# Expert weights in transfers of two units: a graph layer and mixture-of-experts kernel on one core

## The chip, the cores and the metric

The kernel runs on one core of a Trainium2 chip. The metric is the device time of one execution in microseconds. Lower is better. Engines are named as in the profile: PE (TensorE), DVE (VectorE), ACT (ScalarE), POOL (GpSimd) and SP (SyncE, the queue that issues most transfers).

## What is computed

625 nodes with 512 features pass through four residual blocks: a relational graph layer, a grouped mixture of small feed-forward experts, two mean-aggregation graph convolutions, and a feed-forward layer with 8 experts of which each node uses two. The change touches the weights of the last block:

```
def _L1_ffn_ref(x, ln_g, ln_b, w_r, b_r, W1, b1, W2, b2):      # 8 experts, hidden 2048, top 2
    h = (x - mu) * jax.lax.rsqrt(var + LN_EPS) * ln_g + ln_b
    logits = jnp.einsum('btd,ed->bte', h, w_r) + b_r
    topk_vals, topk_idx = jax.lax.top_k(logits, K)
    gates = jax.nn.softmax(topk_vals, axis=-1)
    hid = jax.nn.gelu(jnp.einsum('nd,edf->nef', hf, W1) + b1, approximate=False)
    expert_stack = jnp.einsum('nef,efd->ned', hid, W2) + b2
    mixed = jnp.sum(gathered * gates_flat[:, :, None], axis=1)
    return x + mixed
```

## The kernel before

Each float32 operand is split into a high part (`float32r`) and the rest, the low part, and each product is made of three matmuls. A weight **unit** is 128 partitions by 1024 floats, 512 KB. 36 static units (`STATIC`) serve the first three blocks, in a ring of four buffers `raw` (`RING`).

The last block works by **items**. A node's row is scattered by POOL into `xg_rows`, once for each of its two experts, in slots of 256 rows for one expert; each slot is one item. An item is wide (two tiles of 128 rows) or narrow (one), as many rows as it holds. Which expert serves an item, and how many items there are, is worked out on the chip. The loop over the items (`Fori(0, n_items)`) is written once on each engine. An item uses 16 units (`PER_ITEM`) in the order `ORDER`: eight of the first layer (`h`) and eight of the second (`o`). They run through eight slots (`DEEP`): slots 0 to 3 are `raw`, 4 and 5 lie in the tile `HB`, 6 and 7 in `U`, which earlier blocks used for other things. Their split parts lie in eight more slots (`wsp` and a part of `BIG`).

A unit goes through these steps, with one counter for each:

- SP loads unit m + 8 into its slot when the low part of unit m has been made (L360 and L361: `even_lo` for even units, `odd_lo` for odd ones). At the ninth unit it also issues the load of the next item's rows (L365, L366).
- ACT (`hi_item`) waits for the landing (`item_raw`) and copies the high part (L443). It does this for unit m + 8 in step m, behind the gelu of that step (L643).
- POOL makes the low part of even units (L395), DVE that of odd ones (L973).
- PE (`item`) waits for the low part and uses both parts eight steps after the copy. Before the last four units of an item it transposes the rows of the next (`gather`, L918).

Ahead of the loop SP loads units 0 to 3 of the first item (L340), each when the static unit in its buffer has been split, then 4 and 5 into `HB` once the items are known, then 6 and 7 into `U` once five matmuls (L902) that read from `U` are done (both L347). It then waits for the scattered rows and loads those of item 0 (L353). POOL issues its ten scatters (L414) between the low parts of units 3 and 4.

Of the kernel before, what the change touches and what calls it, by code (L numbers as in the profile page):

```python
# [48 lines left out]
STATIC = 36  # L49
PER_ITEM = 16  # L50
RING = 4
DEEP = 8
# [37 lines left out]
def gnn_moe(nc, x_in, ids_in, ntype_in, rows_in, wstat, wmoe, gate_in, b1_0, b2_0, glnb_in,  # L90
            rb_in, b1_1, b2_1, out):
    with ExitStack() as ctx:
        def sb(name, shape, dt=F32):
            return ctx.enter_context(nc.sbuf_tensor(name, shape, dt))
# [3 lines left out]
        def sem(name):  # L98
            if name not in sems:
                sems[name] = ctx.enter_context(nc.semaphore(name))  # L100
            return sems[name]
# [3 lines left out]
        U = sb("U", [128, NT, D])  # L105
        Z = sb("Z", [128, NT, D])
        HB = sb("HB", [128, NT, D])
        rows_all = sb("rows", [128, 6, D])
        rows = rows_all[0:TP, :, :]
        raw = sb("raw", [128, RING, HU])  # L110
# [83 lines left out]
        def split_slot(k, part):  # L194

            n = k % DEEP
            return wsp[:, n, part, :] if n < RING else more[:, n - RING, part, :]

        def raw_slot(k):

            n = k % DEEP
            if n < RING:
                return raw[:, n, :]
            return (HB if n < RING + 2 else U)[:, 2 * (n % 2):2 * (n % 2) + 2, :].rearrange("p a n -> p (a n)")
# [50 lines left out]
        b2_in, b2_hi = sem("b2_landed"), sem("b2_hi")  # L255
        raw_in = [sem(f"raw_landed{i}") for i in range(RING)]
        weight_hi, weight_lo = sem("weight_hi"), sem("weight_lo")
        item_raw = [sem(f"item_raw_landed{i}") for i in range(DEEP)]
        item_hi, even_lo, odd_lo = sem("item_weight_hi"), sem("item_even_weight_lo"), sem("item_odd_weight_lo")
        work_full, work_drained = sem("work_full"), sem("work_drained")  # L260
        acc_full, acc_drained = sem("acc_full"), sem("acc_drained")
# [43 lines left out]
        @block.sync  # L305
        def _(sp):
            def rows_load(dst0, src0, n, sem_):
                sp.dma_start(rows_all[:, dst0:dst0 + n, :].rearrange("p r n -> p (r n)"),
                             rows_in[src0:src0 + n, :].rearrange("(a r) n -> a (r n)", a=1).partition_broadcast(128)
                             .rearrange("p a n -> p (a n)")).then_inc(sem_, 16)  # L310

            for (j0, j1), sem_ in zip(XPARTS, x_in_s):
                for p0, p1 in PSPLIT:
                    sp.dma_start(X[p0:p1, j0:j1, :], x_in[p0:p1, j0:j1, :]).then_inc(sem_, 16)
            for n in range(STATIC):
                if n == 20:
                    sp.wait_ge(rows_free, 1)
                    rows_load(0, 6, 6, rows_in_s[1])
                    for part in range(3):
                        sp.dma_start(b2f[32 * part:32 * part + 32, :], b2_0).then_inc(b2_in, 16)  # L320
                    sp.wait_ge(blank_ready, 1)
                    for to, sem_ in ((xg_rows, xg_blank), (og_rows, og_in)):
                        sp.dma_start(to.rearrange("(t p) n -> p t n", p=128),
                                     blank.unsqueeze(1).to_broadcast([128, to.shape[0] // 128, D])
                                     ).then_inc(sem_, 16)
                if n >= RING:
                    sp.wait_ge(weight_lo, n - RING + 1)
                sp.dma_start(raw[:, n % RING, :], wstat[n]).then_inc(raw_in[n % RING], 16)
                if n == 1:
                    rows_load(0, 0, 3, rows_in_s[0])  # L330
                if n == 3:
                    for p0, p1 in PSPLIT:
                        sp.dma_start(ids[p0:p1, :, :], ids_in[p0:p1, :, :]).then_inc(ids_in_s, 16)
                    rows_load(3, 3, 3, self_rows_in)

            sp.wait_ge(rows_free, 2)
            rows_load(0, 12, 6, rows_in_s[2])
            for k in range(RING):
                sp.wait_ge(weight_lo, STATIC - RING + k + 1)
                sp.dma_start(raw_slot(k), wmoe[0, k]).then_inc(item_raw[k], 16)  # L340
            sp.wait_ge(rows_free, 3)
            rows_load(0, 18, 2, rows_in_s[3])
            sp.wait_ge(items_ready, 1)
            for k in range(RING, DEEP):
                if k == RING + 2:
                    sp.wait_ge(acc_full, ACC["FB"] + NT)
                sp.dma_start(raw_slot(k), wmoe[0, k]).then_inc(item_raw[k], 16)  # L347

            def item_rows(i):
                return xg_rows[bass.ds(i * SLOTS, SLOTS), :].rearrange("(h p) n -> p h n", p=128)  # L350

            sp.wait_ge(xg_sent, 32 * NT)
            sp.dma_start(xg, item_rows(0)).then_inc(xg_in, 16)  # L353
            n_items = sp.value_load(items[0:1, NI + 1:NI + 2], min_val=1, max_val=NI)
            with sp.Fori(0, n_items) as i:
                here = sp.value_load(items[0:1, bass.ds(i, 1)], min_val=0, max_val=NX - 1)
                after = sp.value_load(items[0:1, bass.ds(i + 1, 1)], min_val=0, max_val=NX - 1)
                for m in range(PER_ITEM):
                    k = m + DEEP
                    sp.wait_ge((even_lo, odd_lo)[m % 2], i * 8 + (m // 2 + 1))  # L360
                    sp.dma_start(raw_slot(k),  # L361
                                 wmoe[bass.ds(here if k < PER_ITEM else after, 1), k % PER_ITEM]
                                 .rearrange("a p n -> (a p) n")).then_inc(item_raw[k % DEEP], 16)
                    if m == DEEP:
                        sp.wait_ge(xt_full, i * 2 + 2)  # L365
                        sp.dma_start(xg, item_rows(i + 1)).then_inc(xg_in, 16)  # L366
            for j in range(NT):
                sp.wait_ge(x_done, j + 1)
                sp.dma_start(out[:, j, :], X[:, j, :]).then_inc(out_done, 16)
            sp.wait_ge(out_done, 16 * NT)  # L370
# [63 lines left out]
        def _(act):  # L434
# [7 lines left out]
            def copy(dst, src, sem_):  # L442
                act.activation(dst, src, ACT.Copy).then_inc(sem_, 1)  # L443
# [11 lines left out]

            def hi_item(i, k):

                act.wait_ge(item_raw[k % DEEP], i * 32 + 16 * (k // DEEP + 1))
                copy(split_slot(k, 0), raw_slot(k), item_hi)

            def norm(name):
# [83 lines left out]
            for k in range(2):  # L545
                act.wait_ge(work_full, WORK["GT"] + k + 1)
                a, b = PARTS[k]
# [65 lines left out]
            for k in range(RING):  # L613
                hi_item(0, k)
# [8 lines left out]
            for k in range(RING, DEEP):  # L623
                hi_item(0, k)
# [11 lines left out]
            with act.Fori(0, n_items) as i:  # L636
                e = act.value_load(items[0:1, bass.ds(i, 1)], min_val=0, max_val=NX - 1)
                for m, (kind, q) in enumerate(ORDER):
                    if kind == "h":
                        act.wait_ge(h_full, i * 8 + (q + 1))  # L640
                        for f in range(2):
                            b = halves(2 + q % 4)[:, f, :]
                            ins = act.activation(b, b, ACT.Gelu, bias=b1e[:, bass.ds(e * 16 + (2 * q + f), 1)])  # L643
                        ins.then_inc(gelu_done, 1)
                    else:
                        act.wait_ge(o_used, i * 8 + (q + 1))
                    if m == PER_ITEM - 1:
                        act.wait_ge(og_in, i * 16 + 16)
                        act.activation(ysf[:, 0, :], ps[0][:, :], ACT.Copy)
                        copy(ysf[:, 1, :], ps[1][:, :], ys_done)  # L650
                    hi_item(i, m + DEEP)
                    if (kind, q) == ("h", 7):
                        gathered(i * 2 + 2)
                act.wait_ge(ys_done, i + 2)
                act.dma_start(og_rows[bass.ds(i * SLOTS, SLOTS), :].rearrange("(h p) n -> p h n", p=128),
                              ysf).then_inc(og_in, 16)
# [995 lines left out]
```

## Time and profile before

| | |
|---|---|
| time, median of 3 runs | 1118.9 us (1113.99 to 1122.57) |
| time of the profiled execution | 1121.38 us |
| its span | 1119.5 us |
| busy: PE, DVE, ACT, POOL | 909.8, 710.5, 444.7, 328.2 us |
| mean granted clock of PE | 0.886 |
| transfers of expert units | 152 of 512 KB, median 4.5 us to landing |

The span is the time between the first and the last instruction. The time of the execution is a little longer. A busy engine isn't the same as an engine that sets the end: the chain of work that ended last, followed back from the last instruction, shows which work did. The granted clock is a share of full speed, 2.4 GHz; 0.5 is 1.2 GHz.

### The profile page before, as it was taken

The numbers are of one execution on the slowest core, as the hardware profiler recorded it, in microseconds if no ns is written. First come the engines' busy times: TensorE is split into PE (matmuls) and PEld (weight loads), VectorE is DVE, ScalarE is ACT, GpSimd is POOL, SyncE is SP. The second block draws the span as 40 slices with busy tenths as digits, with TensorE's granted clock in tenths as the row PEclk, the third lists the DMA queues.
The fourth block names the chain that finished last, engine by engine and source line by source line (L and its number), as shares of the span: only waits on it lengthen the run. The fifth ranks groups of instructions, "written<-read, shape, count | busy, mean of one in ns | idle before, by whom it ended". The sixth has DMA issues, their size and how long they took to land.

```text
span 1119.5 us, 16924 instructions
## 1 busy us (share of the span) xinstructions
PE 909.8 (81%) x5505; PEld 791.7 (71%) x5506; DVE 710.5 (63%) x1316; ACT 444.7 (40%) x753; POOL 328.2 (29%) x159
## 2 busy tenths in 40 slices
PE   3969897999778998739588160999999999999980
PEld 2747796888568885539377130998899999989970
DVE  7892587775687676893664870485375585555582
ACT  2221486543213431131120401475365675646660
POOL 4232200000001554220300145254254464443454
PEclk9989898999798997969899555699699999999995
DMA  7221200000495331120200016585466686656554
GB/s 233 72 76 38 76 0 1 1 1 1 170 364 156 102 99 57 37 95 1 94 1 1 0 44 212 194 275 197 154 204 244 208 286 217 225 187 219 181 181 138
DMA packets 48650, 141.02 MB, mean 126 GB/s; under 512 B 7769, under 2 KB 8150, under 8 KB 48350
## 3 DMA queue, kind: packets, MB, share of 16 engines
q1 hardware_dynamic: 38354, 125.17, 32.5%
q10 hardware_dynamic: 5772, 10.12, 2.7%
q0 software_dynamic: 4480, 5.14, 1.7%
q8 instruction: 27, 0.44, 0.2%
q14 instruction: 17, 0.14, 0.0%
HBM read 118.65 MB, written 21.75 MB: 125 GB/s over the span
## 4 chain that ended last, share of the span: by engine, by line
PE 62%; DVE 16%; issue 9%; POOL 5%; DMA 3%; ACT 2%; DVEq 1%; ACTq 0%; POOLq 0%; SPq 0%
PE bank L682 50%; PE bank L773 7%; DVE stats L980 2%; POOL BIG L395 2%; POOL wsp L395 2%; DVE HB L1391 1%; DVE Z L1025 1%; PE bank L700 1%; DVE BIG L973 1%; DMA U<-in_wmoe 1%; DVE HB L1128 1%; POOL BIG L428 1%; PE bank L902 1%; DMA BIG<-og_rows,slot 1%; PE bank L837 1%
## 5 line engine op out<-in xcount | busy, mean ns | idle before, releaser
L682 PE MATMUL bank<-BIG 128*128 128x512 f32 (+5 forms) x1443 | 247.6, 332 | 0.0
L682 PEld LDWEIGHTS bank<-BIG 128*128 128x128 f32 (+2 forms) x1443 | 218.8, 193 | 24.3
L391 POOL TENSOR_TENSOR wsp<-raw,wsp 128x1024 fp32r<-128x1024 f32 x36 | 90.7, 2537 | 443.9 <-ACT wsp L443 443.9
L395 POOL TENSOR_TENSOR wsp<-raw,wsp 128x1024 fp32r<-128x1024 f32 x40 | 96.5, 2415 | 216.7 <-ACT wsp L443 130.5
L682 PE MATMUL bank<-wsp,BIG 128*125 128x512 f32 (+1 forms) x612 | 156.2, 406 | 4.6 <-DVE BIG L973 3.4
L682 PEld LDWEIGHTS bank<-BIG,wsp 128*128 128x128 f32 x1080 | 142.7, 208 | 9.8 <-issue 7.8
L682 PE MATMUL bank<-BIG,wsp 128*128 128x256 f32 (+1 forms) x1080 | 142.9, 296 | 6.9 <-issue 6.9
L443 ACT ACTIVATE wsp<-raw 128x1024 fp32r<-128x1024 f32 x112 | 115.0, 1055 | 76.1 <-PE bank L682 73.9
L682 PEld LDWEIGHTS bank<-wsp,BIG 128*125 128x125 f32 (+1 forms) x612 | 115.1, 192 | 33.1 <-issue 5.3
L682 PE MATMUL bank<-wsp,XT 128*125 128x512 f32 x480 | 116.5, 405 | 5.0 <-issue 3.2
L682 PEld LDWEIGHTS bank<-wsp,XT 128*125 128x125 f32 x480 | 91.7, 192 | 29.3 <-issue 4.2
L773 PE MATMUL bank<-U,Z 125*125 125x189 f16 (+1 forms) x980 | 88.5, 255 | 14.1 <-DVE U L1240 8.9
L773 PEld LDWEIGHTS bank<-U,Z 125*125 125x125 f16 x980 | 86.3, 142 | 16.6 <-DVE U L1240 10.2
L1583 DVE CAST BIG<-bank 128x512 fp32r<-128x512 f32 x72 | 49.4, 687 | 75.5 <-ACT bank L643 75.5
L643 ACT ACTIVATE bank<-bank,b1e 128x256 f32<-128x256 f32 x144 | 58.4, 444 | 92.9 <-PE bank L682 92.7
L1235 DVE TENSOR_SCALAR Z<-Z 125x626 f16<-125x626 f16 x196 | 72.4, 393 | 33.6 <-PE bank L773 31.1
L973 DVE TENSOR_TENSOR BIG<-bank,BIG 128x512 fp32r<-128x512 f32 (+2 forms) x109 | 71.4, 665 | 27.3 <-ACT BIG L443 24.6
L973 DVE TENSOR_TENSOR wsp<-raw,wsp 128x1024 fp32r<-128x1024 f32 x36 | 64.9, 1802 | 25.4 <-ACT wsp L443 25.1
L443 ACT ACTIVATE BIG<-HB 128x1024 fp32r<-128x1024 f32 (+2 forms) x54 | 47.4, 885 | 80.0 <-DVE HB L1431 54.1
L443 ACT ACTIVATE BIG<-U 128x1024 fp32r<-128x1024 f32 (+1 forms) x63 | 55.2, 889 | 55.9 <-DVE U L1142 33.1
L973 DVE TENSOR_TENSOR BIG<-U,BIG 125x512 fp32r<-125x512 f32 (+1 forms) x43 | 50.6, 1183 | 41.5 <-ACT BIG L443 41.5
L700 PE MATMUL bank<-ident,U 125*128 125x125 f32 x80 | 18.2, 407 | 60.2 <-DVE U L1000 37.2
(208 smaller groups left out, 1078.7 us busy)
## 6 DMA issues: line engine op xcount, KB each, us to landing
raw<-in_wmoe SPq DMA_DIRECT2D x76, 512.0 KB, 4.5
HB<-in_wmoe SPq DMA_DIRECT2D x38, 512.0 KB, 4.5
U<-in_wmoe SPq DMA_DIRECT2D x38, 512.0 KB, 4.6
raw<-in_wstat SPq DMA_DIRECT2D x36, 512.0 KB, 3.5
xg_rows<-BIG SPq DMA_DIRECT2D x1, 6656.0 KB, 24.1
og_rows<-BIG SPq DMA_DIRECT2D x1, 6144.0 KB, 39.1
Z<-xg_rows SPq DMA_DIRECT2D x10, 512.0 KB, 4.5
BIG<-gate_rows ACTq DMA_DIRECT2D x32, 156.5 KB, 3.2
```

The lines of the kernel that those rows point to most:

```text
L391: pool.tensor_tensor(low, raw[:, slot, :], hi.bitcast(F32), ALU.subtract).then_inc(weight_lo, 1)
L395: pool.tensor_tensor(split_slot(k, 1), raw_slot(k), split_slot(k, 0).bitcast(F32), ALU.subtract).then_inc((even_lo, odd_lo)[k % 2], 1)
L428: pool.indirect_dma_start(GO[:, c, j, :], None, og_rows, bass.IndirectOffsetOnAxis(ap=slot[:, j, c:c + 1], axis=0)).then_inc(go_in[j], 16)
L443: act.activation(dst, src, ACT.Copy).then_inc(sem_, 1)
L643: ins = act.activation(b, b, ACT.Gelu, bias=b1e[:, bass.ds(e * 16 + (2 * q + f), 1)])
L682: last = pe.matmul(o_, l, r, start=start and n == 0 and m == 0, stop=stop and n == len(terms) - 1 and m == 2)
L700: last = pe.transpose(b[:, TP * dk:TP * dk + TP], src[0:TP, j, 128 * dk:128 * dk + 128], ident[0:TP, 0:TP])
L773: last = pe.matmul(ps[j][0:TP, 0:CW].rearrange("p (r n) -> p r n", r=NR)[:, :, d0:d0 + dw], ohs[:, u, TP * j:TP * j + TP], ohk[:, u, 0:NR ...
L973: ins = dve.tensor_tensor(dst, src, hi.bitcast(F32), ALU.subtract)
L980: did(dve.bn_stats(stats[:, j, :], src[0:TP, j, :]))
L1235: source = dve.tensor_scalar(ohs[:, u, 0:NP2], iok[:, 0:NP2], es[:, bass.ds(it * UNR + u, 1)], None, ALU.is_equal)
L1583: dve.tensor_copy(HD[:, q % 3, 0, :, :], b).then_inc(hd_hi, 1)
```

## The change

Two neighbouring units are loaded by one transfer of 1 MB, into slots 0 and 1, 2 and 3, 4 and 5, or 6 and 7. Eight landing counters become four. SP waits for the low parts of both units ahead, then issues the pair. ACT waits for the pair's counter before it copies either unit. POOL, DVE and PE keep their instructions.

```diff
-        item_raw = [sem(f"item_raw_landed{i}") for i in range(DEEP)]
+        item_raw = [sem(f"item_raw_landed{i}") for i in range(DEEP // 2)]
...
-            for k in range(RING):
-                sp.wait_ge(weight_lo, STATIC - RING + k + 1)
-                sp.dma_start(raw_slot(k), wmoe[0, k]).then_inc(item_raw[k], 16)
+            def raw_pair(k):
+
+                n = k % DEEP
+                if n < RING:
+                    return raw[:, n:n + 2, :]
+                return (HB if n < RING + 2 else U)[:, 0:4, :].rearrange("p (k a) n -> p k (a n)", k=2)
+
+            for k in range(0, RING, 2):
+                sp.wait_ge(weight_lo, STATIC - RING + k + 2)
+                sp.dma_start(raw_pair(k), wmoe[0, k:k + 2].rearrange("k p n -> p k n")).then_inc(item_raw[k // 2], 16)
             sp.wait_ge(rows_free, 3)
             rows_load(0, 18, 2, rows_in_s[3])
             sp.wait_ge(items_ready, 1)
-            for k in range(RING, DEEP):
+            for k in range(RING, DEEP, 2):
                 if k == RING + 2:
                     sp.wait_ge(acc_full, ACC["FB"] + NT)
-                sp.dma_start(raw_slot(k), wmoe[0, k]).then_inc(item_raw[k], 16)
+                sp.dma_start(raw_pair(k), wmoe[0, k:k + 2].rearrange("k p n -> p k n")).then_inc(item_raw[k // 2], 16)
...
-                for m in range(PER_ITEM):
+                for m in range(0, PER_ITEM, 2):
                     k = m + DEEP
-                    sp.wait_ge((even_lo, odd_lo)[m % 2], i * 8 + (m // 2 + 1))
-                    sp.dma_start(raw_slot(k),
-                                 wmoe[bass.ds(here if k < PER_ITEM else after, 1), k % PER_ITEM]
-                                 .rearrange("a p n -> (a p) n")).then_inc(item_raw[k % DEEP], 16)
+                    sp.wait_ge(even_lo, i * 8 + (m // 2 + 1))
+                    sp.wait_ge(odd_lo, i * 8 + (m // 2 + 1))
+                    sp.dma_start(raw_pair(k),
+                                 wmoe[bass.ds(here if k < PER_ITEM else after, 1),
+                                      k % PER_ITEM:k % PER_ITEM + 2]
+                                 .rearrange("a k p n -> (a p) k n")).then_inc(item_raw[k % DEEP // 2], 16)
...
-                act.wait_ge(item_raw[k % DEEP], i * 32 + 16 * (k // DEEP + 1))
+                act.wait_ge(item_raw[k % DEEP // 2], i * 32 + 16 * (k // DEEP + 1))
```

SP's queue ahead of the loop, before the change: the units for the first item, and the rows of item 0 last.

```order
L340 DMA raw<-in_wmoe 128x1024 x4
L308 DMA rows<-in_rows 128x1024
L347 DMA HB<-in_wmoe 128x1024 x2
L347 DMA U<-in_wmoe 128x1024 x2
L353 DMA Z<-xg_rows 128x2x512
```

The same place after the change:

```order
L347 DMA raw<-in_wmoe 128x2x1024 x2
L308 DMA rows<-in_rows 128x1024
L354 DMA HB<-in_wmoe 128x2x1024
L354 DMA U<-in_wmoe 128x2x1024
L360 DMA Z<-xg_rows 128x2x512
```

Eight transfers have become four, in the same places, and the load of item 0's rows stays behind them.

SP's queue in the middle of an item, before the change: from the waits and loads of slots 6 and 7 (`U`) over the first unit of the item's second half to the next item's rows.

```order
L361 ISA [waits item_even_weight_lo]
L361 DMA U<-in_wmoe 128x1024
L361 ISA [waits item_odd_weight_lo]
L361 DMA U<-in_wmoe 128x1024
L360 REGISTER_ALU
L361 ISA [waits item_even_weight_lo]
L361 DMA raw<-in_wmoe 128x1024
L365 ISA
L366 ISA [waits item_rows_transposed]
L366 DMA Z<-xg_rows 128x2x512
```

The same place after the change:

```order
L369 ISA [waits item_odd_weight_lo,item_even_weight_lo]
L369 DMA U<-in_wmoe 128x2x1024
L367 REGISTER_ALU
L369 ISA [waits item_odd_weight_lo,item_even_weight_lo]
L369 DMA raw<-in_wmoe 128x2x1024
L374 ISA
L375 ISA [waits item_rows_transposed]
L375 DMA Z<-xg_rows 128x2x512
```

Each pair has one wait for both low parts, and the load of the next item's rows stands behind a pair where it stood behind one unit.

## Rows read from the trace of the kernel before

**Rows 1.** The page's first part: busy time, share and instructions of each engine.
```profile
PE 909.8 (81%) x5505; PEld 791.7 (71%) x5506; DVE 710.5 (63%) x1316; ACT 444.7 (40%) x753; POOL 328.2 (29%) x159
```

**Rows 2.** The chain that ended last: start, us, what; between the gathers (L918).
```profile
873.93 36.57 PE bank L682 x258
...
998.75 44.84 PE bank L682 x288
...
1044.47 36.54 PE bank L682 x258
```

**Rows 3.** All waits of ACT in the loop, 740 to 1086 us: total, times, longest.
```profile
ACT bank L643 <- PE bank L682: 80.1, 47, 4.1
ACT BIG L443 <- PE bank L682: 21.5, 21, 1.7
ACT wsp L443 <- PE bank L682: 14.1, 16, 0.9
ACT L643 <- PE bank L682: 13.6, 8, 5.8
ACT Z L649 <- PE bank L682: 9.8, 8, 1.7
```

**Rows 4.** The longest of SP's waits in the loop, 707 to 1086 us.
```profile
SPq L361 <- POOL wsp L395: 120.3, 34, 12.7
```

**Rows 5.** Landings in the loop, 707 to 1086 us, for HB, then for U.
```profile
DMA to landing us min/median/max: 3.3/4.4/6.7
...
DMA to landing us min/median/max: 3.4/4.5/6.5
```

**Rows 6.** Timeline of a narrow item: start, us, engine, instruction [idle before].
```profile
898.77 1.41 SPq L361 DMA_DIRECT2D HB<-in_wmoe  x2
...
900.30 2.39 POOL L395 TENSOR_TENSOR BIG<-U,BIG 128x1024 fp32r<-128x1024 f32 x1 [1.69 <-ACT BIG L443]
...
901.20 2.58 DVE L973 TENSOR_TENSOR BIG<-U,BIG 128x1024 fp32r<-128x1024 f32 x1 [0.18 <-ACT BIG L443]
...
902.85 1.41 SPq L361 DMA_DIRECT2D U<-in_wmoe  x2
...
914.24 1.06 ACT L443 ACTIVATE BIG<-U 128x1024 fp32r<-128x1024 f32 x1
```

**Rows 7.** Window: us, busy PE, PEld, DVE, ACT, POOL, PE's clock, DMA share, GB/s.
```profile
895.00:900.00 5.00, 5.00 (x38) 4.63 (x38) 4.77 (x5) 3.65 (x6) 2.39 (x1) 1.00 0.97 354
```

**Rows 8.** Timeline ahead of the first item.
```profile
672.08 3.13 SPq L347 DMA_DIRECT2D U<-in_wmoe  x2
...
684.15 1.06 ACT L443 ACTIVATE BIG<-U 128x1024 fp32r<-128x1024 f32 x1 [8.61 <-DMA U<-in_wmoe]
...
686.85 1.06 ACT L443 ACTIVATE BIG<-U 128x1024 fp32r<-128x1024 f32 x1 [1.64 <-DMA U<-in_wmoe]
...
689.55 0.38 SPq L353 DMA_DIRECT2D Z<-xg_rows  x1
...
693.05 1.97 PE L918 MATMUL bank<-ident,Z 128*128 128x128 f32 x8 [21.01 <-DMA Z<-xg_rows]
694.21 0.60 ACT L443 ACTIVATE BIG<-bank 128x512 fp32r<-128x512 f32 x1 [6.30 <-PE bank L918]
...
696.23 1.45 SPq L361 DMA_DIRECT2D U<-in_wmoe  x2
```

**Rows 9.** Windows at changes of items, columns as in rows 7; then SP's issue.
```profile
787.70:790.10 2.40, 0.01 (x1) 0.01 (x1) 0.33 (x1) 2.03 (x3) 0.72 (x1) 0.91 0.43 79
790.10:817.60 27.50, 27.50 (x120) 26.34 (x120) 9.62 (x12) 10.53 (x15) 6.93 (x3) 0.51 0.43 151
778.30:831.40 53.10, 50.59 (x270) 46.82 (x269) 25.38 (x27) 25.64 (x37) 18.73 (x8) 0.74 0.52 171
872.90:910.30 37.40, 37.40 (x268) 34.62 (x266) 26.56 (x26) 25.30 (x37) 18.64 (x8) 1.00 0.71 242
...
788.58 2.91 SPq L361 DMA_DIRECT2D U<-in_wmoe  x2
```

## The prediction

> **What bounds the kernel now.** I read the page's totals first, then the chain that ended last, then who waits for whom in the loop over the expert items, and only then the transfers. TensorE is busy for 81% of the 1119.5 us span [rows 1]. In the loop the chain is PE from gather to gather: 36.57 and 36.54 us into a narrow item, 44.84 us between wide ones [rows 2]. Narrow means one tile of 128 rows, wide two; by the lengths in that view four of the nine items are narrow. So the question is whether anything that PE's work hangs on waits for a transfer of expert weights.
>
> ScalarE is the one engine that waits for landed weights (the hi copy, L443). Its waits in the loop are all for PE; the DMA is not in the list once [rows 3]. The sync queue, SP, waits for the low parts, the largest of these waits 120.3 us in 34 times [rows 4]. It stands ready long before a buffer is free, so what it costs to issue a transfer is nowhere on the path. The weight transfers land a median 4.4 to 4.5 us after their issue, and at most 6.7 us [rows 5].
>
> **Part one, the loop.** Per item 16 transfers of 512 KB become 8 of 1 MB. What goes is 8 issues of 0.33 us on a queue that mostly waits: 0. What is added: the first unit of each pair waits for the second unit's low part, and ScalarE's copy of the first waits for both halves to land.
>
> How late is that? The lead has to be read where it is shortest, in a narrow item, whose pairs of units follow each other in 4.1 us (the transfers into the next two slots went at 898.77). There GpSimd ends the even low part at 900.30 + 2.39 = 902.69 and VectorE the odd one at 901.20 + 2.58 = 903.78; the two transfers into U go at 902.85 and about 903.9 (two within 1.41 us, the second its last 0.33). ScalarE copies the first U half again at 914.24 [rows 6]. Now one transfer goes at about 903.9, so the lead shrinks from 11.4 to 10.3 us. In a wide item the eight units between a low part and the next use of its slot take longer, by about half of 44.84 − 36.54 = 8.3 us, and the lead grows by that.
>
> How long does 1 MB take to land? The trace of before has no such transfer in the loop. From below: no less than the shortest 512 KB, 3.3 us. From above: twice the longest in the loop, 2 × 6.7 = 13.4 us [rows 5]. I take 6.0 us: the median 4.5 us plus another 0.52 MB at 354 GB/s, the rate of a stretch in which the transfer engines are 97% busy [rows 7], 1.5 us. It is nearer the lower end because the halves were already issued 1.1 us apart and shared the engines. 10.3 − 6.0 leaves 4.3 us of cover, so the term is 0. Without that cover each us of lateness would hold ScalarE, with the gelu of the next step queued behind the copy, and through it VectorE's split of the hidden rows and PE.
>
> The demand on the transfer engines doesn't change: 1.05 MB per 4.1 us in a narrow item is 256 GB/s, against the 354 GB/s that the trace shows with 512 KB transfers. The Trainium skill (DMA: Bandwidth & Descriptors, Bandwidth) says to batch transfers to 1 MiB or more to get at least 75% of peak. By the fit on that page (2.0 us plus bytes over 436 GB/s, in Anatomy of one DMA, which is GpSimd's path) a pair would land in an estimated 4.4 us; by that the cover is wider and the sum is still 0, since no engine waits for a landing there.
>
> Behind SP's longer wait stands the load of the next item's rows (L366), held back by one more low part, at most VectorE's 2.58 us [rows 6]. It is issued at the start of an item and wanted some ten units later: 0. The prefetches behind the last item are used by nobody, but ScalarE copies them too, with the lead of a narrow item: 0.
>
> **Part two, the first four units.** They are issued while the static weights run out and wanted only after the second convolution: 0.
>
> **Part three, units 4 to 7 at the start.** This place is tight. U's two transfers are issued from 672.08 us beside the scatters of rows, and ScalarE copies their halves at 684.15 and 686.85 [rows 8]. As one pair both copies wait for the second landing: the first slips by 2.7 us, and the two end at 686.85 + 2 × 1.06 = 689.0. ScalarE's next work is the copy of the transposed rows at 694.21, 5.2 us later. GpSimd's two low parts then end at about 692.7, and SP's next U pair, which wants them, was issued at 696.23. What PE waits for, 21.0 us long, is the load of gathered rows, issued at 689.55 when the last scatter is in [rows 8]. The bytes that share the engines with the scatters are the same. Unknown is the order: the two issues took 3.13 us, so the second was held for 2.8 us, and is now part of one issue. Bounds −2.8 and +2.8 us; I take 0, since the scatters end after all weights have landed (689.55 against 686.85), and the same bytes have to pass before that.
>
> **Sum.** 0 + 0 + 0 against the profiled execution, 1121.38 us. That execution lies 2.5 us above the median of the three runs, 1118.9 us, and the forecast stands beside the median: 1119 us.
>
> **Rivals.** First, late landings (slower). If a pair lands later than 10.3 us after its issue, ScalarE stalls in the narrow items. Price at the upper bound: 13.4 − 10.3 = 3.1 us per narrow item at the U pair, four of them, 12.4 us: 1131 us. For it: at the start U's second half took from 672.4 to 686.85, 14.4 us. Against it: in the loop nothing took over 6.7 us, and ScalarE has some idle time at every step. 5%.
>
> Second, PE's clock (faster). Between the second and third item PE stands still from 787.7 to 790.1 us for nothing that the profile shows, and its clock, full before, is at half (1.2 of 2.4 GHz) for the next 27.5 us. From gather to gather that wide-to-narrow change takes 53.1 us; the next one, without the gap, takes 37.4 us at full clock [rows 9]. At the gap the first of two weight transfers into U is issued (788.58); the changed kernel issues the pair at the second one's time, 788.58 + 2.91 − 0.33 = 791.2, behind the gap. If the gap is a fetch of code that this traffic holds up, it goes, and with it 53.1 − 37.4 = 15.7 us: 1103 us. Against it: the transfer engines were 43% busy there, which holds up little. 7%. The Trainium skill (TensorE: Matmul & The Clock Gate, HAM oscillation) says that waits between groups of matmuls put the clock back to half, so that the next group starts cold. The trace agrees, with 0.51 behind the gap.
>
> Third, the same mechanism the other way (slower): a gap opens at another change of items, whose fetch or wait the larger bursts hold up. Price again 15.7 us, 1135 us. Decisive is whether PE's clock falls. No such gap stands in the profile after the third item, so 4%.
>
> Fourth, a gain because PE's matmuls themselves are slowed by transfer traffic that now falls otherwise. The two narrow stretches of 36.57 and 36.54 us speak against it, since their traffic differs. Put at 1%, 1108 us, with 3%.
>
> **How the numbers follow.** No change holds 81%: 1119 us, with 1112 to 1125 from the spread of the runs and the 2.8 us of the start. A difference under 1% (11 us) is about what a measurement of this kernel can't tell from none. Faster by over 1%: the second rival and most of the fourth, 9%. Slower by over 1%: the first and the third, 9%, and 1% for a start that ends later than its bound. That leaves 81% within 1%. The range for 8 in 10 is 1108 to 1130 us: it takes in the bounds of the start and leaves out the two clock cases and the far end of the first rival.
>
> **What would show it.** In the changed kernel ScalarE should have no wait for a DMA in the loop; pairs should land in 5 to 7 us; ScalarE's first copy from U at the start should come at about 687 us and PE's first wait should still end at about 693 us; narrow and wide items should keep their lengths. The forecast is wrong if pairs take over 10 us to land, if the gap before the third item and its half clock go or move, or if the load of gathered rows goes more than 3 us away from 689.5 us.

## The result: 0.9% faster, through PE's clock

Over 20 runs each, the changed kernel has a median of 1105.8 us and the kernel before 1118.8 us. The ratio of the two kernels over all runs is 0.9914, 95% interval 0.9889 to 0.9938. It is nearer to 1 than the ratio of the medians, 0.988, because 6 of the changed kernel's 20 runs are some 10 us slower than the rest. The forecast was 1119 us, with 1108 to 1130 us for 8 in 10; the median lies outside, on the side of my second rival (1103 us), which I had given 7%.

The profiled execution took 1104.88 us and its span is 1103.0 us, 16.5 us less than before. Where they went is read from the chain that ended last (start, us, what), beside [rows 2]:

```profile
786.29 28.61 PE bank L691 x222
814.90 0.90 PE bank L927 x8
...
857.41 36.57 PE bank L691 x258
...
982.23 44.84 PE bank L691 x288
...
1027.95 36.53 PE bank L691 x258
```

The items from the fourth on keep their lengths to 0.01 us. From the gather for the fourth item (831.4 us before, 814.9 now) to the end both kernels take 288.1 us. What is gone lies ahead. The windows at the third item's start, with the columns of [rows 9]:

```profile
785.40:786.30 0.90, 0.07 (x2) 0.03 (x1) 0.00 (x0) 0.73 (x2) 0.88 (x1) 1.00 1.03 423
786.30:814.90 28.60, 28.60 (x224) 27.27 (x225) 23.30 (x21) 19.72 (x29) 14.03 (x6) 1.00 0.68 234
776.20:814.90 38.70, 37.87 (x270) 34.74 (x269) 27.20 (x26) 25.34 (x37) 18.82 (x8) 1.00 0.65 223
```

PE's gap of 2.5 us is down to 0.8 us, the clock behind it is 1.00 in place of 0.51, and from gather to gather this change of items takes 38.7 in place of 53.1 us: 14.4 us. The other 2.1 us come from ahead of this stretch: its first gather stands at 776.2 in place of 778.3. (A gather transposes the rows of the next item before the last four units of the running one, so this stretch runs from the end of the second item into the third.)

What I had forecast of the transfers holds. ScalarE's waits from 725 to 1086 us are still all for PE, beside [rows 3]:

```profile
ACT bank L652 <- PE bank L691: 76.0, 51, 2.0
ACT BIG L452 <- PE bank L691: 20.7, 20, 1.7
ACT wsp L452 <- PE bank L691: 13.3, 15, 0.9
ACT Z L658 <- PE bank L691: 10.1, 9, 1.7
ACT L652 <- PE bank L691: 9.1, 8, 1.7
```

And the pairs land in a median 4.8 us, a little under the 5 to 7 us that I had forecast, where one unit took 4.4 to 4.5. The landings into HB in the loop, beside [rows 5]:

```profile
DMA to landing us min/median/max: 4.7/4.8/5.7
```

The start of the items, beside [rows 8]:

```profile
681.94 2.00 ACT L452 ACTIVATE BIG<-U 128x1024 fp32r<-128x1024 f32 x2 [7.04 <-DMA U<-in_wmoe]
...
686.40 0.37 SPq L360 DMA_DIRECT2D Z<-xg_rows  x1
...
689.94 1.97 PE L927 MATMUL bank<-ident,Z 128*128 128x128 f32 x8 [18.44 <-DMA Z<-xg_rows]
...
697.52 2.82 PE L691 MATMUL bank<-BIG,wsp 128*128 128x128 f32 x12 [5.61 <-issue]
```

The gathered rows are loaded 3.1 us sooner, but PE then waits 5.6 in place of 4.4 us ahead of its first item, for nothing that the profile shows.

```profile
DMA  0000000000000000000009999996001034007979
...
q1 hardware_dynamic: 38, 0.16, 43.7%
...
q1 hardware_dynamic: 151, 0.55, 85.8%
q8 instruction: 1, 0.02, 2.8%
```

The engines are idle until about 784.1 us, then the packets of the even HB transfer (issued at 783.08) begin, and the fetch starts inside them, at about 786.0. After the change, 781 to 783 us:

```profile
DMA  0000000000000000000000900000000000000000
...
q8 instruction: 1, 0.02, 2.8%
q1 hardware_dynamic: 1, 0.00, 0.0%
```

The fetch starts at about 782.1 with the engines idle, 5.9 us after the gather at 776.2. The HB pair is issued only at 782.59, as it waits for the odd low part. Before the change the same distance from the gather at 778.34 would be 784.2, where the even transfer's packets had just begun; the fetch came 1.8 us later than that. PE's restart comes 4.1 to 4.2 us after the start of the fetch in both (790.09 and 786.27), and so 1.7 us later relative to the gather. **Theory A** is therefore: one early transfer of 512 KB stands in the way of one fetch of PE's code, PE's gap grows from 0.8 to 2.5 us, and the clock falls. **Theory B** is that size and number of the transfers matter (fewer issues, completions and packets). A third possibility is the start, where the loads of the first item changed too.

The Trainium skill (Runtime: NRT & Kernel Launch, Instruction fetch mechanics) says that the sequencer fetches its code through a queue of its own in 16 KiB blocks, and that a taken branch to a page outside the loaded ones stalls until it is fetched. The trace agrees as to block and queue; the third item is where PE turns back to the narrow branch.

After the change the profile names another releaser for what is left of PE's gap, GpSimd's low part of an even unit:

```profile
PE bank L691 <- POOL BIG L404: 0.8, 1, 0.8
```

That is a coincidence in time. In the run below in which the gap is gone, the same low part runs at the same distance from the gather, and PE works through it without a stop:

```profile
791.77 2.39 POOL L395 TENSOR_TENSOR BIG<-U,BIG 128x1024 fp32r<-128x1024 f32 x1 [3.13 <-ACT BIG L443]
...
793.15 4.02 PE L682 MATMUL bank<-BIG,wsp 128*128 128x128 f32 x35
```

### The profile page after: what moved, and what is told of

Read it like the earlier page. It is cut to its first block, busy times and chain, and to the rows that moved or that the text cites. A ratio compares the mean times of both kernels' runs of the same rounds, so it can differ in the third digit from the quotient of the medians.

```text
span 1103.0 us, 16776 instructions
## 1 busy us (share of the span) xinstructions
PE 898.2 (81%) x5505; PEld 781.3 (71%) x5506; DVE 711.5 (65%) x1316; ACT 444.4 (40%) x753; POOL 328.6 (30%) x159
## 4 chain that ended last, share of the span: by engine, by line
PE 61%; DVE 16%; issue 9%; POOL 7%; ACT 2%; DMA 2%; DVEq 1%; ACTq 0%; POOLq 0%; SPq 0%
PE bank L691 50%; PE bank L782 7%; POOL BIG L404 2%; DVE stats L989 2%; POOL wsp L404 2%; DVE HB L1400 1%; PE bank L709 1%; DVE Z L1034 1%; DVE BIG L982 1%; POOL xg_rows L423 1%; DVE HB L1137 1%; POOL BIG L437 1%; PE bank L846 1%; DVE Z L1038 1%; DMA BIG<-og_rows,slot 1%
## 5 line engine op out<-in xcount | busy, mean ns | idle before, releaser
L691 PE MATMUL bank<-BIG 128*128 128x512 f32 (+5 forms) x1443 | 243.3, 328 | 0.0
L691 PEld LDWEIGHTS bank<-BIG 128*128 128x128 f32 (+2 forms) x1443 | 214.6, 189 | 23.8
L691 PEld LDWEIGHTS bank<-BIG,wsp 128*128 128x128 f32 x1080 | 135.4, 199 | 9.3 <-issue 6.0
L691 PE MATMUL bank<-BIG,wsp 128*128 128x256 f32 (+1 forms) x1080 | 135.5, 286 | 6.4 <-issue 5.6
L691 PE MATMUL bank<-wsp,XT 128*125 128x512 f32 x480 | 118.8, 411 | 4.8 <-issue 3.0
L982 DVE TENSOR_TENSOR wsp<-raw,wsp 128x1024 fp32r<-128x1024 f32 x36 | 66.6, 1851 | 23.7 <-ACT wsp L452 23.5
L452 ACT ACTIVATE BIG<-U 128x1024 fp32r<-128x1024 f32 (+1 forms) x63 | 55.1, 889 | 53.1 <-DVE U L1151 33.5
L691 PE MATMUL bank<-XT,wsp 128*128 128x314 f32 (+1 forms) x384 | 61.2, 322 | 6.5 <-DVEq L1354 6.1
```

What stands on the lines that cost most here:

```text
L691: last = pe.matmul(o_, l, r, start=start and n == 0 and m == 0, stop=stop and n == len(terms) - 1 and m == 2)
L982: ins = dve.tensor_tensor(dst, src, hi.bitcast(F32), ALU.subtract)
```

## Experiments

All are timed against the kernel before on the same chip, which had medians of 1119.1 to 1120.2 us there. Mean clock is that of the whole execution. In the profiled runs without the fall at the third item it is 0.892 to 0.896, with 27 us at half clock there 0.884 and 0.886, and with 14 to 21 us 0.887 to 0.893. So a mean clock near 0.892 doesn't tell by itself, and of the runs that weren't profiled the clock is only a hint.

### Time of issue or size, in the loop

Both transfers of a pair late, but still two:

```diff
                     sp.wait_ge((even_lo, odd_lo)[m % 2], i * 8 + (m // 2 + 1))
+                    if m % 2 == 0:
+                        sp.wait_ge(odd_lo, i * 8 + (m // 2 + 1))
```

> The kernel before, with the loop's transfers still of 512 KB, but both of a pair issued only when both low parts are done; ahead of the loop nothing is changed. Theory A (time of issue): before the third item a fetch of code for PE collides with the even half's transfer into HB, issued 1.6 us earlier than its pair's; issued late, the fetch goes ahead of it. Then the 2.5 us gap of PE and the 27 us at half clock go, the load of item 0's rows stays at about 689.5 us, mean clock 0.896, time near 1108 us (ratio 0.990). Theory B (size and count of transfers: fewer issues and completions): the gap stays, mean clock 0.886, 1119 us (ratio 1.00).

Measured: 1107.6 us, ratio 0.9911 (0.9877 to 0.9945). It has the whole gain with 512 KB transfers and nothing changed ahead of the loop.

The reverse, pairs of 1 MB in the loop and single transfers for units 4 to 7 of the first item:

```diff
-            for k in range(RING, DEEP, 2):
+            for k in range(RING, DEEP):
...
-                sp.dma_start(raw_pair(k), wmoe[0, k:k + 2].rearrange("k p n -> p k n")).then_inc(item_raw[k // 2], 16)
+                sp.dma_start(raw_slot(k), wmoe[0, k]).then_inc(item_raw[k // 2] if k % 2 == 0 else first_odd[k // 2 - 2], 16)
...
```

> The change without its part at units 4 to 7 of the first item, which are four transfers of 512 KB as before; the loop loads pairs. Theories A and B both say that the gap goes, 1108 us, ratio 0.990, with the load of item 0's rows at about 689.5 us. The rival that the start's 3 us decide the gap says 1119 us. Against the run with two late 512 KB transfers it tells what size itself brings: A says nothing.

Measured: 1108.2 us, ratio 0.9920 (0.9881 to 0.9960). The loop alone brings the gain, and size adds nothing to late issue that these runs can tell.

The profiled run of the late single transfers shows something more. Its gap is 1.2 us, between the other two, and its clock did fall behind it, for a shorter time; it took 1112.8 us, clock 0.890. Its windows at the third item:

```profile
785.50:786.70 1.20, 0.03 (x1) 0.01 (x1) 0.00 (x0) 1.05 (x3) 0.86 (x1) 1.00 1.04 406
786.70:804.00 17.30, 17.30 (x82) 16.72 (x82) 6.51 (x8) 7.94 (x13) 3.39 (x2) 0.54 0.47 159
804.00:823.40 19.40, 19.40 (x144) 18.34 (x144) 15.79 (x13) 11.65 (x17) 10.56 (x5) 0.97 0.55 202
```

So a short gap doesn't rule out the fall. Of the changed kernel's 20 runs 14 lie at 1103.7 to 1107.2 us (clock 0.894 to 0.898) and 6 at 1113.7 to 1118.3 us (0.885 to 0.888). The six look like runs with the fall, but none of them was profiled, so that is not shown. Nor is the early transfer's cost certain in each run: two of the 31 runs of the kernel before on this chip took 1107.8 and 1111.6 us, at clocks of 0.895 and 0.894.

### The start

Pairs only for units 4 to 7 of the first item; the loop as before:

```diff
+PAIRED = (4, 6)
...
-                sp.dma_start(raw_slot(k), wmoe[0, k]).then_inc(item_raw[k], 16)
+                if k - k % 2 not in PAIRED:
+                    sp.dma_start(raw_slot(k), wmoe[0, k]).then_inc(item_raw[k], 16)
+                elif k % 2 == 0:
+                    sp.dma_start(raw_pair(k), wmoe[0, k:k + 2].rearrange("k p n -> p k n")).then_inc(item_raw[k], 16)
...
```

> Pairs only ahead of the loop, for units 4 and 5 and units 6 and 7 of the first item; the loop's transfers and waits are those of the kernel before. The start's share alone: the load of item 0's rows goes at about 686.5 in place of 689.5 us. Theory A: the gap before the third item stays, about 1116 us, ratio 0.997, clock 0.886. A rival (the gap depends only on when the loop starts) would have it go: 1105 us, ratio 0.988.

Measured: 1119.8 us, ratio 1.000 (0.9977 to 1.0023). The gap stays (2.7 us, half clock behind it), as expected. The 3 us that I had allowed the start do not show: the rows' load went at 685.5 us in this profile, but single transfers gave 685.4, 686.3, 687.0 and 687.5 us in the profiles of four kernels whose start was that of before. So 689.5 us in [rows 8] was a late draw, and no gain of the pairs at the start is shown.

### Which transfer

The first attempt to delay only one HB transfer:

```diff
+                    if m == 12:
+                        sp.wait_ge(odd_lo, i * 8 + (m // 2 + 1))
```

> The kernel before, with one wait added: in each item the even transfer into HB for units 4 and 5 of the next item (m = 12) also waits for the odd low part; all else is as before. Theory A, in its narrow form, says that this one transfer is the one that the fetch meets: the gap before the third item goes, 1108 us, ratio 0.990. If another transfer (U's, or the sum of the traffic) is behind it, the gap stays, 1119 us. Theory B: 1119 us.

Measured: 1120.5 us, ratio 1.0007 (0.998 to 1.0035), gap 2.7 us. It was the wrong transfer. SP's turn m waits for the low part of unit m, which is made eight steps ahead of PE's use of it; at the change of items SP stands at m = 4, while m = 12 falls in the middle of an item. The run serves as a control: delaying the same slot elsewhere does nothing. The next one has `m == 4`:

> The run with the one late HB transfer delayed the wrong one: SP's turn m = 4 stands at the change of items, m = 12 in the middle of one. Here the kernel before has its added wait at m = 4 alone. Theory A (a fetch of code, due 5.8 us after the gather, meets the even half of this transfer): the gap before the third item goes, mean clock 0.896 in most runs, 1108 us, ratio 0.990 to 0.992. If it is the sum of many transfers: gap stays, 1119 us.

Measured: 1107.3 us, ratio 0.9907 (0.9877 to 0.9936). Nine of twelve runs have clock 0.894 to 0.896; the other three have 0.882 to 0.887 and took 1114.6 to 1124.3 us, of which the slowest isn't in the ratio. In the profile the gap is 0.8 us and the clock stays at 1.00:

```profile
786.10:786.90 0.80, 0.04 (x1) 0.00 (x0) 0.00 (x0) 0.63 (x2) 0.80 (x1) 1.00 1.03 420
777.10:815.50 38.40, 37.62 (x267) 34.49 (x266) 27.16 (x26) 25.34 (x37) 18.75 (x8) 1.00 0.70 235
```

One wait for one of sixteen transfers per item is the whole gain. The reverse, the changed kernel with this one pair single and early again:

```diff
+                    if m == 4:
+                        sp.dma_start(raw_slot(k), ...).then_inc(item_raw[2], 16)
+                        sp.wait_ge(odd_lo, i * 8 + (m // 2 + 1))
+                        sp.dma_start(raw_slot(k + 1), ...).then_inc(hb_odd, 16)
+                        continue
...
```

> The changed kernel, but with the two transfers into HB at m = 4 single and each issued at its own time, as before the change; the other seven pairs stay. Theory A: the gap comes back, mean clock 0.885, 1117 to 1119 us, ratio 1.00. Theory B (fewer and larger transfers): 7 of 8 pairs are left, 1107 us, ratio 0.991.

Measured: 1117.9 us, ratio 0.9976 (0.9950 to 1.0002). Seven of eight pairs are left and the gain is gone: some 2 us remain, which the interval can't tell from none. The gap is back:

```profile
785.10:787.90 2.80, 0.04 (x1) 0.00 (x0) 0.66 (x1) 2.03 (x3) 0.87 (x1) 1.00 0.41 159
787.90:802.00 14.10, 14.05 (x74) 13.96 (x75) 4.46 (x6) 5.37 (x9) 2.35 (x1) 0.59 0.34 106
775.90:823.00 47.10, 44.29 (x269) 40.84 (x268) 26.15 (x26) 25.53 (x37) 18.70 (x8) 0.86 0.54 183
```

And the transfer that my prediction named, the first into U, with `m == 6` in place of `m == 4`:

> The kernel before with the added wait at m = 6 alone: the first of the two U transfers, which before the change is issued in the gap itself at 788.6 us, is issued at 791. My second rival named this one. Theory A: it comes after the late fetch, so the gap stays, 1119 us, ratio 1.00. The rival as it was forecast: gap gone, 1108 us.

Measured: 1119.6 us, ratio 1.0010 (0.9982 to 1.0038), gap 2.6 us. It is not U's.

The nine profiles that have the fetch fall into two groups by this one transfer. Times are in us, the fetch's start counted from the gather ahead of it:

| even HB transfer | profiles | fetch starts | PE's gap |
|---|---|---|---|
| early | before; late at m = 12; late at m = 6; pairs at the start; all pairs but this | 7.7 to 7.9 | 2.5 to 2.8 |
| late | changed kernel; late at m = 4 | 5.9 | 0.8 |
| late, and the fetch's packet takes 1.2 to 1.3 in place of 0.9 to 1.0 | late single transfers; loop pairs | 5.9 | 1.2 |

PE starts again 4.1 to 4.2 us after the fetch's start, or 4.5 and 4.6 us in the last row. So the length of the gap follows the fetch's start and length in each profile.

### Is it PE's code?

Here PE's queue gets 128 increments of a semaphore that nobody waits for. No weight transfer changes and no work is added in the loop; the loop's code moves to another place.

```diff
+            for _ in range(128):
+                pe.nop().then_inc(sem("padding"), 1)
             gather(16)
```

> The kernel before with 128 increments of an unused semaphore in PE's queue ahead of the loop, where PE stands 21 us waiting for item 0's rows. No transfer of weights and no work moves; the loop's code stands elsewhere in its 16 KB blocks. Theory A (the gap is a fetch of PE's code that meets a transfer): the fetches fall at other times, and the gap before the third item goes or changes its place or length; if it goes, 1108 us, clock 0.896. A theory that has the gap come from semaphores or data (ScalarE's result copy, the pair into U) says that it stays at 2.5 us and 1119 us.

Measured: 1110.5 us, ratio 0.9924 (0.9894 to 0.9954), and all eight runs within 1109.2 to 1112.0 us. The chain through the first changes of items:

```profile
696.58 1.95 PE bank L918 x8
704.62 37.95 PE bank L682 x222
742.57 0.90 PE bank L918 x8
743.46 40.76 PE bank L682 x270
784.22 0.87 PE bank L918 x8
785.10 36.57 PE bank L682 x258
```

The third item takes 36.57 us, like every later narrow one. From 731 us to the last item the kernel before has six fetches on q8 (first line), this one none (the other four lines; its last fetch stands just ahead, at 730.6 us):

```profile
q8 instruction: 6, 0.10, 0.1%
...
q1 hardware_dynamic: 21184, 73.41, 60.4%
q10 hardware_dynamic: 2448, 4.72, 3.4%
q0 software_dynamic: 952, 0.95, 1.1%
q14 instruction: 1, 0.01, 0.0%
```

The price stands at the start, where PE's first item begins at 704.6 in place of 699.5 us: PE comes there 1.3 us later, stands 23.2 us where it stood 21.0, because of the increments, and waits 6.1 in place of 4.4 us ahead of the item. With half of them moved ahead of the transposes T5, where PE waits 23.5 us:

> The kernel before with the same 128 increments of an unused semaphore, 64 of them ahead of the transposes T5 (PE stands 23.5 us there) and 64 ahead of the first gather (21 us). The run with all 128 ahead of the gather lost some 5 us there, since they took 23 us. Theory A: the loop's code stands as in that run, no gap before the third item, and the start costs nothing: 1105 us, ratio 0.988, with a narrow spread of single runs and clock 0.896. If the gain of the run before came from something in the start, it is lost here: 1119 us.

Measured: 1106.7 us, ratio 0.9891 (0.9863 to 0.9920); six runs from 1104.6 to 1111.0 us. The gain is there with the start as it was. The narrow spread that I had expected is not: two runs at 1109.2 and 1111.0 us have a clock of 0.891, and what slowed them isn't known.

The changed kernel with the same shift:

> The changed kernel with the same code shift. Theory A: the third of the changed kernel's runs that are at 1114 to 1118 us (clock 0.886) go too, as no fetch is left that a transfer can meet; median 1104 us, ratio 0.986, all runs within 4 us. Against the run before with the shift, the pairs bring no more than 1 to 2 us of the start. If the slow third has another cause, it stays.

Measured: 1105.6 us, ratio 0.9875 (0.9848 to 0.9902); five runs from 1104.4 to 1106.7 us. The third item takes 36.57 us in both. The slow group of the changed kernel's runs doesn't appear in the five, which is few: with 6 in 20 as its share, five runs without one come up by luck once in six. This is the version with the lowest ratio, but its interval overlaps that of the change (0.9889 to 0.9938), so I can't call it faster than that.

## Why the prediction was wrong

- **The loop's landings: right.** The cover held. Pairs land in 4.8 us against my 6.0 and the 10.3 us lead, and ScalarE waits for none. The Trainium skill's fit (DMA: Bandwidth & Descriptors, Anatomy of one DMA) had given an estimated 4.4 us, which is nearer; both gave 0.
- **First rival (late landings): right to give it little.** The longest pair into HB took 5.7 us.
- **The start: mechanism of no effect, size of the scatter off.** The term 0 holds in time (1.000 with pairs there alone). But ScalarE's first U copy came at 681.9, not at 687 us, and PE's first wait ended at 689.9, not at 693; the rows' load went 3.1 us early, past the 3 us that I had named as a sign of being wrong. Single transfers alone move that load over 685.4 to 689.5 us. Bounds of 2.8 us from one draw said less than they seemed to.
- **The step that failed: the loop's term, put at 0.** I took the sum's 0 + 0 + 0 for the forecast because nobody waits for a landing. That the change issues the first transfer of each pair later was costed only for its own consumer. The runs show that the later issue of one of them takes PE's gap from 2.5 to 0.8 us and keeps the full clock behind it, 14.4 us between the two profiles. That it shared the engines with a fetch of code, which no list of waits names, was left to a rival at 7%. The argument against it was "43% busy there, which holds up little", read in the gap of 787.7 to 790.1 us. By theory A the fetch had met its traffic before that, from 784.1 us on, where the engines ran at up to nine tenths and more. I read the window of the stall, not that ahead of it.
- **The rival itself: right mechanism as far as it is shown, wrong transfer, price nearly right.** It named U's transfer, issued in the gap; it is HB's, issued 4.5 us ahead of PE's stop. Priced at 15.7 us, the profiled runs show 14.4, mostly because 0.8 us of gap remain. In the medians it is 13 us and over all runs 0.9% (about 10 us), because part of the runs stays slow.
- **Third and fourth rivals:** no new gap opened, and the narrow stretches kept 36.57 and 36.53 us, so nothing here shows that traffic slows the matmuls themselves.
- **The 1%:** I had written that a difference under 1% is about what a measurement can't tell from none. The interval is 0.25% to either side, so 0.9% is clear. The ratio does lie within the 1% that I had given 81%, but that is no merit of the forecast, which was "no change".

What is shown: the time of issue of one transfer sets the gap (two experiments one way, one the other, two controls), and the place of PE's code does too; where no fetch is left there, no gap is left. What is argued: that the fetch waits behind the weight packets on a transfer engine. Its late start in five profiles and both kinds of experiment fit this, but no run shows the fetch's own request. Why no code is fetched after the third item stays open, and so does what slows part of the runs in which the gap is short.

## What to carry to other kernels

When a profile has a stall with no releaser and half clock behind it, price the whole stretch (here 2.5 us of gap cost 14.4), and look for the instruction queue's packets in the microseconds ahead of the stall, beside whatever transfer was issued there. A change that only moves transfers in time can win or lose such a stretch although no engine waits for the transfers. A shift of the code by instructions that do nothing (here 128), where the engine waits anyway, is a cheap test of it.

## What the runs showed of the hardware

- 1.05 MB in one transfer landed in a median 4.8 us where 0.52 MB took 4.4 to 4.5.
- PE's clock fell at a gap of 2.5 to 2.8 us in each of the five profiles that had one. Of two with 1.2 us it fell in one (late single transfers) and stayed in the other (loop pairs); twice it stayed at 1.00 behind 0.8 us.
- Time at half clock behind such a gap was not always the same: 27 us in the kernel before and with pairs at the start, 20 us with the late transfer at m = 12, 14 us with all pairs but one and with the late transfer into U. Behind the gap of 1.2 us it was 17 us.
- The fetch of 16 KB took 0.9 to 1.3 us in these nine profiles, and PE went on 4.1 to 4.6 us after its start.
- 128 increments of a semaphore in PE's queue came 0.15 us apart, 19.6 us from the first to the last; PE stood 23.2 us there.
